# Recurrent cell with fused direction weights, and the first attention layer's norm, projection and segment terms by groups

### Which function is being tuned?

```python
# third layer
feat_in, feat_out = h @ W_in.T + b_in, h @ W_out.T + b_out
a_in  = seg_mean(feat_in[src], dst)       # mean over the edges that enter a node
a_out = seg_mean(feat_out[dst], src)      # mean over the edges that leave it
a  = concat(a_in, a_out)
gi = a @ w_ih.T + b_ih;  gh = h @ w_hh.T + b_hh
r, z = sigmoid(i_r + h_r), sigmoid(i_z + h_z)
n = tanh(i_n + r * h_n)
x = x + (1 - z) * n + z * h
# fourth layer, twice: h = elu(batchnorm(gat(h)))
xw = h @ W;  al_s, al_d = head_sums(xw * a_src), head_sums(xw * a_dst)
e  = leaky_relu(al_s[src] + al_d[dst])
out = segment_sum(softmax_by_dst(e) * xw[src], dst) + b
```

### Which lines change?

It has three parts. (1) The products of W_in and W_out with w_ih are formed once, early, and replace w_ih (fuse_weights); the biases of both directions go through w_ih once too, split in a high and a low row (gate_bias). A group of the cell then multiplies the sums by a broadcast row of 1/count (cell_rows on DVE), and its gates get three more products, gate_bias by a broadcast row of "has edges". Both rows are turned and stored to DRAM during the loop over LOADS, and SP loads them per group to all partitions (inv_wide, has_wide). (2) Norm, projection and copy to TAB of the first attention layer stand inside the loop over the cell's groups: statistics of chunk c after group last_group(c)+1, square root and division in the next, projection in the one after; ACT, not DVE, copies to TAB. (3) The table is stored in three pieces (STORED), and the small tables are loaded behind the last; TAB, ring and their neighbours change places. The diff, cut:

```diff
+        STORED = ((0, 8), (8, 11), (11, XG))
+        def last_group(c):
+            return (CB * c + CB - 1) // GW
+        def projected(g):
+            return [u for u in range(XG) if last_group(chunk_of(u)) + 3 == g]
@@ SP @@
+                if m == ROWS_AT + 12:
+                    sp.wait_ge(s["early_ready"], 4)
+                    for x in range(2):
+                        sp.dma_start(rows_d[x].rearrange("k (b p) -> (k b) p", p=P), degree_rows[:, P * x:P * x + P])\
+                          .then_inc(s["rows_stored"], 16)
-            sp.wait_ge(s["segs_stored"], 64)
-            sp.wait_ge(s["gru_done"], GROUPS)
-            sp.dma_start(places, place_d).then_inc(s["segs_loaded"], 16)
-            sp.dma_start(other, other_d).then_inc(s["segs_loaded"], 16)
-            sp.dma_start(xs_d, X[:, :, :].rearrange("p b f -> p (b f)")).then_inc(s["x_moved"], 16)
+            sp.wait_ge(s["piece_used"], 3 * SLOTS + 2 * len(LOADS))
+            for g in range(GROUPS):
+                lo, w = GW * g * P, min(GW, NB - GW * g) * P
+                need(sp, "gru_aT", 2 * (g - 1))
+                need(sp, "gru_gates", 3 * (g - 1))
+                for k in range(2):
+                    sp.dma_start(inv_wide[g % 2][:, k, 0:w], rows_d[0, k, lo:lo + w].partition_broadcast(P))\
+                      .then_inc(s[f"cell_in{g % 2}"], 16)
+                    sp.dma_start(has_wide[64 * k:64 * k + 64, g % 2, 0:w].bitcast(f32),
+                                 rows_d[1, k, lo:lo + w].partition_broadcast(64)).then_inc(s[f"cell_in{g % 2}"], 16)
             for j in range(2):
-                sp.wait_ge(s["table_ready"], XG * (j + 1))
-                sp.dma_start(table_d[j].rearrange("(b p) f -> p b f", p=P), TAB).then_inc(s["table_stored"], 16)
+                store_table(j, 0)
+                store_table(j, 1)
+                if j == 0:
+                    sp.wait_ge(s["gru_done"], GROUPS)
+                    sp.dma_start(xs_d, X[:, :, :].rearrange("p b f -> p (b f)")).then_inc(s["x_moved"], 16)
+                store_table(j, 2)
+                if j == 0:
+                    sp.dma_start(places, place_d).then_inc(s["segs_loaded"], 16)
+                    sp.dma_start(other, other_d).then_inc(s["segs_loaded"], 16)
 @@ PE, cell_gates @@
+                pe.wait_ge(s[f"cell_in{g % 2}"], 64 * (g // 2 + 1))
+                for x, at in enumerate((4, 5, 6)):
+                    t_.matmul(PS[:, at, 0:w], gate_bias[x], has_wide[:, g % 2, 0:w], start=(at == 6), stop=False)
 @@ PE, loop over the groups @@
             for g in range(GROUPS):
+                ready = projected(g)
                 if g + 1 < GROUPS:
                     cell_rows(g + 1)
+                if ready:
+                    turn_first(ready[0])
                 cell_gates(g)
-                if g + 1 < GROUPS:
-                    cell_turn(g + 1)
+                if ready:
+                    weigh_first(ready[0])
+                    turn_first(ready[1])
                 if g >= 1:
                     cell_back(g - 1)
+                if ready:
+                    weigh_first(ready[1])
+                for u in ready[2:]:
+                    turn_first(u)
+                    weigh_first(u)
             cell_back(GROUPS - 1)
+            for c in (NCB - 2, NCB - 1):
+                for u in projected(last_group(c) + 3):
+                    turn_first(u)
+                    weigh_first(u)
 @@ ACT, loop over the groups, behind the sigmoids @@
+                if ready:
+                    table_first(ready[0])
+                    turned_first(ready[1])
 ...
+                sqrt_first(g)
+                if ready:
+                    table_first(ready[1])
+                for u in ready[2:]:
+                    turned_first(u)
+                    table_first(u)
 @@ DVE, cell_rows and the end of a group @@
+                dve.wait_ge(s[f"cell_in{g % 2}"], 64 * (g // 2 + 1))
+                need(dve, "gru_gates", 3 * (g - 1))
+                for k, sums in enumerate((AT[:, GW * g * P:GW * g * P + w], AR(AT1(GW * g), w))):
+                    v_.tensor_tensor(aT[g % 2][:, k, 0:w], sums, inv_wide[g % 2][:, k, 0:w], ALU.mult).then_inc(s["gru_aT"], 1)
...
                 if g >= 1:
                     cell_added(g - 1)
+                divide_first(g)
+                spread_first(g)
             cell_added(GROUPS - 1)
+            spread_first(GROUPS)
+            divide_first(GROUPS + 1)
```

More of the change, by code:

```diff
@@ L1301, in _ @@
                 first_load, last_load = m % PER_V < 2, m % PER_V >= PER_V - 2
+                if m == ROWS_AT:
+                    pe.wait_ge(s["early_ready"], 3)
+                    for x, v_rows in enumerate((inv, has)):
+                        last = t_.transpose(PS[0:2 * NB, 6, P * x:P * x + P], v_rows[:, :, :].rearrange("p t b -> p (t b)"), ident[:, :])
+                    last.then_inc(s["early_products"], 1)
+                if m == PER_V:
+                    pe.wait_ge(s["early_ready"], 4)
                 for h in range(2):
@@ L1322, in cell_rows @@
                 need(pe, "gru_hT", g)
-                need(pe, "gru_aT", 2 * g)
                 for x in range(w):
@@ L1353, in cell_gates @@
                     for at, lo in ((4, 0), (6, 2 * D), (5, D)):
-                        last = t_.matmul(PS[:, at, 0:w], wih[:, k, lo:lo + D], aT[g % 2][:, k, 0:w], start=(at == 6 and k == 0),
+                        last = t_.matmul(PS[:, at, 0:w], wih[:, k, lo:lo + D], aT[g % 2][:, k, 0:w], start=False,
                                          stop=(k == 1))
@@ L1497, in _ @@
             for j in range(2):
-                project(j)
+                if j == 1:
+                    project(j)
                 for k in range(BATCHES):
@@ L1929, in weighed, with fuse_weights @@
                 dve.wait_ge(s["w_used"], NMG * k + g + 1)
+            def fuse_weights():
+                dve.wait_ge(s["early_products"], 2)
+                link(v_.tensor_copy(Wt[:, 2:4, :], PS[:, 4, 0:2 * D].rearrange("p (k f) -> p k f", f=D)))
+                dve.sem_inc(s["early_ready"])
+                link(v_.memset(n_bias[:, :].bitcast(f32), 0.0))
+                dve.wait_ge(s["early_products"], 3)
+                link(v_.memset(rz_bias[:, :, :].bitcast(f32), 0.0))
+                for k in range(2):
+                    link(v_.tensor_copy(wih[:, k, :], PS[:, 4 + 3 * k, 0:3 * D]))
+                    for x in range(3):
+                        term = PS[0:1, 5 + k, x * D:(x + 1) * D]
+                        high, low = (gate_bias[x][64 * k + 32 * y:64 * k + 32 * y + 1] for y in range(2))
+                        link(v_.tensor_copy(high, term))
+                        link(v_.tensor_tensor(low, term, high.bitcast(f32), ALU.subtract))
             dve.wait_ge(s["x_loaded"], 32)
@@ L1959, in _ @@
             sums_of(2)
+            for t, count in ((0, deg[:, :]), (1, cnt_out[:, :])):
+                link(v_.tensor_scalar(has[:, t, :], count, 1.0, None, ALU.min))
+                link(v_.tensor_scalar(stat[:, 2, :], count, 1.0, None, ALU.max))
+                link(v_.reciprocal(inv[:, t, :], stat[:, 2, :]))
+            dve.sem_inc(s["early_ready"])
             for m, (v, c, s_) in enumerate(LOADS):
```

225 lines of the change are left out of this document (127 added, 98 removed).

### What did one profiled run look like?

How to read it: one execution, slowest core, us unless ns; L and a number is a source line. 1 busy time by engine, 2 the same in 40 slices (tenths; PEclk the granted TensorE clock), 3 DMA queues, 4 the chain that set the end, 5 groups by cost and what they waited for, 6 DMA issues and landing times.

```text
span 6948.5 us, 88258 instructions
## 1 busy us (share of the span) xinstructions
PE 5364.8 (77%) x33473; PEld 4148.3 (60%) x33473; DVE 5325.4 (77%) x7393; ACT 2096.0 (30%) x3331; POOL 3230.4 (46%) x3274
## 2 busy tenths in 40 slices
PE   6999989999998887377777777774377777777773
PEld 5999978788786664245555555553255555555552
DVE  7999974788882345588888888877588888888876
ACT  3555544545564443111111111122011111111111
POOL 1222100000000001777777777764777777777763
PEclk9999999999999998699998888887688888888885
DMA  4332367777889960345454454551354454544552
GB/s 149 125 135 121 138 242 253 240 265 240 294 283 228 228 134 29 83 127 128 114 129 120 123 128 114 129 141 43 71 128 119 124 129 114 129 125 117 129 133 78
DMA packets 1103585, 1021.21 MB, mean 147 GB/s; under 512 B 467159, under 2 KB 957805, under 8 KB 1098966
## 3 DMA queue, kind: packets, MB, share of 16 engines
q1 hardware_dynamic: 998246, 790.99, 39.3%
q0 software_dynamic: 104976, 225.47, 13.4%
HBM read 569.77 MB, written 346.75 MB: 132 GB/s over the span
## 4 chain that ended last, share of the span: by engine, by line
POOL 42%; issue 14%; PE 4%; DVE 3%; ACT 0%; DMA 0%; SPq 0%; POOLq 0%; DVEq 0%; ACTq 0%
POOL arena L865 39%; POOL arena L873 2%; PE PS L1354 1%; POOL segment_terms L846 1%; PE PS L1432 1%; PE PS L1445 0%; PE PS L1491 0%; PE PS L1350 0%; POOL arena L851 0%; PE PS L1333 0%; DVE arena L2199 0%; DVE arena L2200 0%; DVE arena L2296 0%; DVE arena L2295 0%; DVE arena L2287 0%
## 5 line engine op out<-in xcount | busy, mean ns | idle before, releaser
L865 POOL DMA_INDIRECT arena<-table,arena x2944 | 2789.3, 947 | 897.2 <-issue 897.2
L2095 DVE TENSOR_TENSOR arena<-shift,PS 128x1664 bf16<-128x1664 bf16 (+1 forms) x768 | 1319.5, 1778 | 3.3
L1078 ACT ACTIVATE arena<-PS 128x396 f32<-128x396 f32 (+1 forms) x1078 | 526.0, 490 | 1944.0 <-PE PS L1432 1937.5
L1222 PE MATMUL PS<-count_pieces,node_halves 128*128 128x512 f32 (+1 forms) x4704 | 1084.5, 388 | 34.9 <-ACT count_pieces L935 25.2
L1445 PE MATMUL PS<-X,arena 128*128 128x396 bf16 x5952 | 1038.8, 331 | 0.0
L1222 PEld LDWEIGHTS PS<-count_pieces,node_halves 128*128 128x128 f32 x4704 | 858.0, 189 | 206.2 <-issue 23.1
L1432 PE MATMUL PS<-arena 128*128 128x132 f32 x6272 | 945.9, 317 | 2.6 <-DVE arena L2081 2.6
L1432 PEld LDWEIGHTS PS<-arena 128*128 128x128 f32 x6272 | 908.3, 224 | 47.8 <-issue 2.8
L1410 PE MATMUL PS<-ident,arena 128*32 128x128 f32 x392 | 100.8, 410 | 1015.3 <-DMA arena<-table,arena 1015.3
L1161 PE MATMUL PS<-arena 128*128 128x49 bf16 x7936 | 804.4, 278 | 24.4 <-DVE arena L1663 22.0
L1445 PEld LDWEIGHTS PS<-X,arena 128*128 128x128 bf16 x5952 | 570.5, 97 | 419.0 <-issue 4.7
(11 more groups left out here) (373 smaller groups left out, 4914.5 us busy)
## 6 DMA issues: line engine op xcount, KB each, us to landing
arena<-counts SPq DMA_DIRECT2D x315, 896.0 KB, 4.8
segment_sums<-arena SPq DMA_DIRECT2D x96, 2176.0 KB, 10.9
counts<-arena SPq DMA_DIRECT2D x31, 3136.0 KB, 9.4
arena<-table,arena POOLq DMA_INDIRECT x2944
vec<-edge_rows SPq DMA_DIRECT2D x192, 64.0 KB
arena<-counts SPq DMA_DIRECT2D x21, 448.0 KB, 3.4
table<-arena SPq DMA_DIRECT2D x2, 3332.0 KB, 14.4
arena<-table SPq DMA_DIRECT2D x2, 3332.0 KB, 15.3
```

What stands on the lines that cost most here:

```text
L865: g_.indirect_dma_start(out=ring[n % RING][:, i, :], out_offset=None, in_=table_d[j][:, :], in_offset=bass.IndirectOffsetOnAxis(ap=other[: ...
L1078: c_.activation(out_rows[:, g:g + width, 0:SW], PS[:, 4 + m % 2, 0:width * SW].rearrange("p (t f) -> p t f", f=SW), ACT.Copy)\
L1222: last = t_.matmul(PS[:, 2 + g % 2, 0:w].rearrange("p (u r) -> p u r", r=CK), X2[:, blk, t, :], PC[:, n % 3, 0:units(g), b, :], start=(blk ...
L2095: last = v_.tensor_tensor(spots[t][:, lo:hi, :], block_at[:, t, :].unsqueeze(1).broadcast_to([P, hi - lo, P]), PS[:, 3, P + lo:P + hi].uns ...
```

### How fast was the old version?

| | |
|---|---|
| runs of the kernel | 6958.94, 6963.87, 6974.56 us (median 6963.87) |
| the profiled execution | 6950.34 us; from first to last instruction (span) 6948.5 us |
| busy: PE, DVE, ACT, POOL | 77%, 77%, 30%, 46% of the span |
| mean granted TensorE clock | 0.897 of 2.4 GHz |
| chain that ended last | POOL 42%, issue 14%, PE 4%, DVE 3%; by line POOL L865 39% |

### What happened to the run time?

Run time went down by 0.81%.

The changed kernel takes 6911.32 us (median of 6 runs, 6903.13 to 6914.43) against 6964.03 before (6 runs): ratio 0.9919, 95% interval [0.9909, 0.993]. The forecast was 6906; the gain is 52.7 us where it had 57.5. In the profiled pair, on which the sum was made, the gain is 47.2 (6950.34 to 6903.13), so 10.3 of the sum is missing there.

What follows compares the result with a forecast made beforehand. POOL's gathers in both attention layers were taken as the bound: first gather 58.5 us earlier, less 1.0 for fused weights and turned-counts stage, gives 57.5; 6963.9 - 57.5 = 6906 us. Own range 6890 to 6922 (chance 0.56), outer range 6878 to 6940.

Steps and rivals of the forecast that it cites:

- 35.5 + 107.8 - 0.5: Gates 0 to 11: 35.5 us for norm and projection, 11 groups of 9.8, less 0.5 for the first; given as 142.5.
- the four terms named for the lower end of the range: For 6878: clock holds, last store takes 6, nothing lost ahead, waits for the norm a microsecond shorter each.
- the list of signs: What would show it right, including cell groups of about 9.8 us at 1, 2, 5, 7 and 10.
- The rival with late loads: Cell's broadcast loads land at 11 instead of 6 us after the gate: 20 to 25 us lost, time 6929; chance 0.20.
- five stands at 1.7: Cell's loop: four PE waits and the stand in round 8 each lose 1.7 us to the lower clock, 8.5 in all.
- The rivals on the clock: PE clock in the loop: holds, about 12 us back, 6894, chance 0.17; or stays low throughout, 6960 at 0.67, chance 0.07.
- The cell itself gains nothing: Cell's loop: gate 11 ends at 2706.6 after norm waits and clock loss, so the cell by itself brings no saving.
- 0.5 late: Fused weights ahead of the cell: some 7 us of work in DVE's 6.5 us wait, 0.5 late, bounded by 0 and 3.
- I take 0.5 for these: Turned-counts stage: reciprocals, two transposes and two small stores hide in DVE's waits for DMA, costing 0.5 us.
- without that cover: Turned-counts stage: if DVE's DMA waits did not hide the reciprocals, transposes and small stores, they would cost 3 us.
- the high and low parts ... are over ..., as before: Tail: DVE and ACT need some 24 us for these parts, over before 32 gathers (40 us) come in; no cost.
- The rule weighed: ACT table switches in the loop: 1.28 us by the row, taken, against 2.66 by the skill; sum then 2.8 smaller.

Runs made afterwards that it cites:

- E4: Changed kernel with statistics, division, projection and table copies of the first attention layer all behind the cell's loop: 6898.86 us, ratio 0.9938 to the kernel before.
- E7: Changed kernel with the cell's four broadcast loads per group issued only when the state of the group two before is there: 6901.9 us (one run).
- E2: Changed kernel with 28 unread turns of the unit matrix on PE in the waits of rounds 4, 6, 8 and 11: 6886.33 us, ratio 0.992 to before.
- E3: Changed kernel with the table stored in one store instead of three pieces, in both layers: 6902.27 us, ratio 0.9943 to the kernel before.
- E10: Changed kernel, unedited, traced on a third chip beside the kernel before: profiled gain 46.7 us.
- E1: Changed kernel with the projection of each chunk one group later in the cell's loop: 6865.8 us, ratio 0.9889 to the kernel before.
- E8: Changed kernel with the square root of the first attention layer's norm replaced by a copy on ACT, so its table loads go: 6894.27 us (one run).

### Why the prediction held, and where it was off

| from ... to (profiled pair) | forecast | measured | miss |
|---|---|---|---|
| cell's start against before | +1.0 | +5.5 | 4.5 |
| cell's start to end of gates 0 | 12.9 | 14.65 | 1.7 |
| gates 0 to gates 11 | 151.0 | 151.0 | 0.0 |
| gates 11 to first ring gather | 58.4 | 59.7 | 1.3 |
| first ring gather to end of span, against before | 0 | +2.7 | 2.7 |
| outside the span | 0 | +0.1 | 0.1 |

The misses add up to the 10.3. On the runs' scale 4.8 are left, since the profiled execution of before lay 13.7 below its median and that of the changed kernel 8.2; that this halves the miss is luck, as the three profiled pairs (47.2, 45.0, 46.7) agree on a gain 10 to 12.5 below the sum. Two steps of the working do not come out as written: 35.5 + 107.8 - 0.5 is 142.8, not 142.5, and the four terms named for the lower end of the range take off some 20 from 6906, not the 28 that 6878 needs. Neither bears on the result.

*One group of the cell, its loads.* 9.8 forecast; 9.75 in groups 2 and 3, and 9.7 over all of E4. Groups 5, 7 and 10, which the list of signs had at 9.8 too, took 12.0: the turn, product and copies of the pair behind the gates, which the sum has at 2.4, fall into them. The loads of full groups landed 6.2 to 6.8 behind the gate (6); nothing waited for them on the path. The rival with late loads did not come, and E7, where they land at 10.1 to 12.8, shows that 20 to 25 was too dear: 8.7.

*Norm and projection inside.* The waits, forecast at 6.4, 5.3, 5.3 and 5.4, are 5.8, 5.1, 5.1 and 5.7. By E2 the clock behind these four cost 8.2, which leaves 142.8 from gates 0 to 11, just what the terms of the working add up to. The working had 8.5 for five stands at 1.7: the four cost 2.1 each on average, and the fifth, in round 8, cost nothing in this trace (W_hh 2.74 in round 9) but 1.4 in E2, E3 and E10. That the stretch agrees to a tenth is luck; E10, the same kernel, has 153.0. E1 shows the waits as a cause, E2 the clock. The rivals on the clock fall: it neither held (0.92 over the loop, 0.98 before) nor stayed low.

*"The cell itself gains nothing"* holds of the changed kernel's order: gate 11 ends at +165.7. That the saving lies in the norm's overlap does not follow from it: E4 has most of the gain with no overlap at all, because POOL's scatters then follow gates 11 that end at +122 instead of +162 (before) or +166 (changed).

*The first gates.* 1.7 of the miss. W_hh ran at the lower clock nearly from end to end (5.18 against 2.79), 2.4 lost instead of 1.2, and it began 0.7 later after the cell's start than the sum of 1.44, 0.6 and 0.92 had it.

*The start.* The step that failed: "0.5 late" and "I take 0.5 for these". The fused weights cost 1.8 to 1.9 in the three pairs: from the product of lower and corner to the first products by counts PE took 15.0 to 15.1 before (914.78 to 929.87) and 16.7 to 17.0 in every trace of the changed kernel and its variants (913.64 to 930.53 here). The stage of the turned counts is 3.6 to 5.9 longer in three pairs, of which the rows explain about 1. The 3 "without that cover" was too little as well: it priced the instructions that were added. What paces that stage is the transfers, for which ACT and DVE wait; these came later, the last of them behind a fetch of instructions, for which no term of the sum stood.

*The tail.* 59.7 for 58.4: part 11 a microsecond late (+18.9 for 18.0), the landing sooner (first rows at +40.5 for 42.1), but 19.1 for the first rows instead of 16.3. These 2.8 come from a step that the prediction put at nothing, "the high and low parts ... are over ..., as before". Before, DVE ran these parts (L2231 and L2236) to 2797.8, ahead of the first rows (from 2807.3). Now it first waits for the gather rows, whose load stands behind the last store of the table, and then works on them (L2356 and L2361) beside the first rows:

```profile
2757.83 0.18 DVE L2346 MEMSET arena<- 32x4 f32 x2 [17.79 <-DMA arena<-gather_rows]
```

In E4 the gather rows land at 2740.0, 14.5 ahead of the first rows, and these take 16.65. Loading them earlier in the changed kernel was not run.

*The rule weighed.* The Trainium skill (ScalarE: Activation LUTs, What ACT_TABLE_LOAD costs) adds a drain of about 1.38 to each load of 1.28. In the rows of round 4 the load begins 0.02 behind the tanh and the root 0.01 behind the load, so no drain stands there; and E8's 1.5 to 3.3 lies within the 1.3 to 3.5 that the loads alone were expected to give.

### What carries over to other kernels?

Work put into a loop is worth the time at which its inputs are ready there: the same operations one group later were worth 34.5 us instead of 6 to 8, since in the earlier place PE stood still for DVE and then ran slower. Before an overlap is credited, ask what the tail would be without it; here POOL's 49 scatters, one behind the other, filled much of the time that was saved. A stage that DMA paces hides work of the engines, but not further transfers: here two small stores cost about 1. And a load that is moved out of the way of one engine can move another engine's work: DVE's high and low parts came to stand beside POOL's first rows, for 2.8.

### What did the runs show of the hardware?

An indirect gather on POOL that starts while DVE is in an instruction with two SBUF operands is longer by the rest of that instruction. The 13 first rows took 18.9 to 20.0 in the traces of the changed kernel and all its variants but E4, 16.3 in the kernel before, where DVE stood still beside them (all at 0.94 to 0.97), and 16.65 in E4, where DVE was through 2.4 us after their start. Two of the changed kernel's, each with the DVE instruction ahead of it:

```profile
2760.78 1.12 DVE L2356 TENSOR_TENSOR X<-arena,X 128x924 bf16<-128x924 f32 x1
2760.86 1.85 POOL L909 DMA_INDIRECT arena<-table,first_idx  x1 [0.30 <-issue]
...
2765.35 1.11 DVE L2356 TENSOR_TENSOR X<-arena,X 128x924 bf16<-128x924 f32 x1
2765.52 1.76 POOL L909 DMA_INDIRECT arena<-table,first_idx  x1 [0.30 <-issue]
```

At 2760.86 the DVE instruction had 1.04 left, and the gather took 0.91 more than 0.94; at 2765.52 it had 0.94 left, and the gather took 0.82 more. Over the first rows of all fourteen traces, 52 of the 53 gathers that met a rest of more than 0.15 were longer by that rest less 0.11 to 0.13, and every gather that met no such instruction took 0.94 to 0.98. The Trainium skill (SBUF — State Buffer, SBUF: two separate sides) describes a port pair as an exclusive lock between a DVE instruction with two SBUF inputs and a GpSimd one that reads SBUF: the first to start holds it for its whole length, and the other stands. The rows agree with it.
